# Language-model tower on one core: order of the first loads and weight splits

## The edit

The q weights are loaded ahead of the three tables; the loads of k, v and o wait until the gathered rows have landed. On DVE the statistics, the aggregate and the normalisation of batch 0 stand before the split of the q weights, xt before the split of the k weights, and the split of w_o stands in slot 1, behind the low part of the values, instead of in slot 0, behind the rope of k.

```diff
@@ -124,12 +124,12 @@
         @block.sync
         def _(sp):
             sp.dma_start(ids[:], a["ids"][0]).then_inc(s["ids_in"], 16)
+            sp.dma_start(wraw["q"], wsrc["q"]).then_inc(s["wq_in"], 16)
             sp.dma_start(ident[:], a["ident"][:, :]).then_inc(s["tables_in"], 16)
             sp.dma_start(mask_f, a["mask"][:, :]).then_inc(s["tables_in"], 16)
             sp.dma_start(rope_k[:], a["rope"][:, :, :]).then_inc(s["tables_in"], 16)
-            for k in "qkv":
-                if k == "v":
-                    sp.wait_ge(s["emb_in"], 16 * TB)
+            sp.wait_ge(s["emb_in"], 16 * TB)
+            for k in "kv":
                 sp.dma_start(wraw[k], wsrc[k]).then_inc(s[f"w{k}_in"], 16)
             sp.dma_start(wraw_o, a["wo"].rearrange("h d m -> d h m")).then_inc(s["wo_in"], 16)
 
@@ -438,14 +438,14 @@
                 if h == 5:
                     normalise2(b - 1, range(2 * half, 2 * half + 2))
 
+            stats_of(0, range(TB))
+            aggregate(0)
+            normalise(0)
             after(dve, "w_hi", 4)
             low_of(w_qkv["q"][1][:], wraw["q"], w_qkv["q"][0][:], "w_lo")
-            stats_of(0, range(TB))
-            aggregate(0)
+            xt(0)
             after(dve, "w_hi", 5)
             low_of(w_qkv["k"][1][:], wraw["k"], w_qkv["k"][0][:], "w_lo")
-            normalise(0)
-            xt(0)
             after(dve, "w_hi", 6)
             low_of(w_qkv["v"][1][:], wraw["v"], w_qkv["v"][0][:], "w_lo")
 
@@ -460,9 +460,6 @@
                         inverse(b, h - 2, 3, 4)
                     if live:
                         rope(b, h, "k")
-                    if isinstance(b, int) and b == 0 and h == 0:
-                        after(dve, "w_hi", 7)
-                        low_of(w_o[1][:], wraw_o, w_o[0][:], "w_lo")
                     if ok(h - 3):
                         after(dve, "o_hi", n - 3 + 1)
                         low_of(oT[1][:], o_ps[:], oT[0][:], "o_lo")
@@ -481,6 +478,9 @@
                         for i, t in enumerate(V_SLOT[h]):
                             after(dve, "v_hi", 2 * TB * b + t + 1)
                             low_of(v[1][:, t, :], proj_ps[i][:], v[0][:, t, :], "v_lo")
+                    if isinstance(b, int) and b == 0 and h == 1:
+                        after(dve, "w_hi", 7)
+                        low_of(w_o[1][:], wraw_o, w_o[0][:], "w_lo")
                     if len(slots) == H and h == 7:
                         xt(b + 1)
                     layernorm2(b, h, 1)
```

## What the kernel has to compute

```python
h = take(weight, token_ids)                       # 8 x 512 tokens, 256 wide
h = h + attn(layernorm(h), w_aq, w_ak, w_av, w_ao)
h = h + ffn(layernorm(h), Wr, W1, b1, W2, b2)     # 8 experts, each takes its top 1024 tokens

def attn(x, w_aq, w_ak, w_av, w_ao):              # 8 heads of 128, causal
    q, k, v = einsum('btm,mhd->bthd', x, w)       # for each of the three weights
    q, k = rope(q), rope(k)
    p = softmax(einsum('bihd,bjhd->bhij', q, k) / 128 - 1e30 * mask)
    return einsum('bihd,hdm->bim', einsum('bhij,bjhd->bihd', p, v), w_ao)
```

## Where the time went without the edit

| what | value |
|---|---|
| time, median of 3 runs | 1289.47 us (1289.21 to 1291.32) |
| the profiled execution: time, span | 1292.28 us, 1290.4 us |
| busy share of the span | PE 89%, PEld 76%, DVE 71%, ACT 47%, POOL 58% |
| mean granted clock of TensorE, of full speed | 0.959 |
| issue to landing: in_wq, in_wk, in_wv, in_wo (1 MB each) | 6.1, 9.6, 4.9, 8.5 us |
| issue to landing: in_ident (64 KB) | 2.1 us |

### Its profile

One profiled execution on the slowest core, in us unless ns is written; L12 is line 12 of the kernel. 1 busy time (PEld: TensorE's weight loads), 2 busy tenths in 40 slices (PEclk: granted clock), 3 DMA queues, 4 the chain that ended last, 5 costly groups with the idle time before them and its releaser, 6 DMA issues. The chain is left out here.

```text
span 1290.4 us, 21944 instructions
## 1 busy us (share of the span) xinstructions
PE 1146.1 (89%) x7255; PEld 982.8 (76%) x7255; DVE 913.9 (71%) x1980; ACT 609.0 (47%) x1306; POOL 743.0 (58%) x783
## 2 busy tenths in 40 slices
PE   3899999999999999999999988015999999999995
PEld 2688887888878878878878863004999999999994
DVE  5788888898898898998988853775555555554422
ACT  3455555545545545545555543102554554554541
POOL 3676686676776766775766630006644844844425
PEclk9999999999999999999999999556999999999997
DMA  5000100100100100100000001304423523523212
GB/s 183 1 18 1 38 30 0 37 28 0 41 24 0 41 24 0 41 24 33 28 5 33 18 1 34 106 0 133 111 37 100 129 38 99 129 37 99 34 17 33
DMA packets 42170, 57.60 MB, mean 45 GB/s; under 512 B 8896, under 2 KB 34944, under 8 KB 41984
## 3 DMA queue, kind: packets, MB, share of 16 engines
q0 software_dynamic: 13824, 21.24, 9.1%
q1 hardware_dynamic: 28288, 35.58, 8.2%
HBM read 35.71 MB, written 16.91 MB: 41 GB/s over the span
## 5 line engine op out<-in xcount | busy, mean ns | idle before, releaser
L1125 DVE TENSOR_TENSOR hT_lo<-hid,hT_hi 128x512 fp32r<-128x512 f32 x128 | 89.2, 698 | 179.1 <-ACT hT_hi L1243 166.2
L268 ACT ACTIVATE prob<-bank,row_min 128x512 f32<-128x512 f32 (+3 forms) x256 | 135.9, 531 | 112.7 <-DVE row_min L389 112.6
L199 POOL TENSOR_SCALAR prob<-prob,row_inv 128x512 f32<-128x512 f32 (+3 forms) x256 | 134.5, 536 | 68.4 <-DVE row_inv L393 66.9
L1241 ACT ACTIVATE hid<-up,b_e 128x512 f32<-128x512 f32 x128 | 88.0, 688 | 155.0 <-PE up L1308 141.7
L339 DVE TENSOR_TENSOR pT_lo<-bank,pT_hi 128x384 fp32r<-128x384 f32 (+1 forms) x192 | 114.4, 596 | 50.2 <-ACT pT_hi L248 50.1
L949 POOL DMA_INDIRECT got<-routed_rows,tokens x64 | 86.3, 1349 | 103.4 <-DVE tokens L1119 84.9
L212 POOL TENSOR_TENSOR kT_lo<-k_cos,kT_hi 128x512 fp32r<-128x512 f32 x64 | 82.4, 1288 | 78.1 <-ACT kT_hi L248 78.1
L248 ACT ACTIVATE oT_hi<-bank 128x512 fp32r<-128x512 f32 x64 | 38.3, 599 | 185.7 <-PE bank L519 175.7
L206 POOL TENSOR_TENSOR q_cos<-q_cos,q_sin 128x512 f32<-128x512 f32 x64 | 82.3, 1286 | 55.4 <-DVE q_sin L376 55.2
L969 POOL DMA_INDIRECT out<-y,tokens x64 | 103.8, 1622 | 17.3 <-issue 14.8
L389 DVE TENSOR_REDUCE row_min<-bank 128x1 f32<-128x512 f32 (+3 forms) x256 | 112.6, 481 | 0.2
(11 more groups left out here) (196 smaller groups left out, 3853.0 us busy)
## 6 DMA issues: line engine op xcount, KB each, us to landing
raw<-in_w SPq DMA_DIRECT2D x16, 1024.0 KB
emb_res<-emb SPq DMA_DIRECT2D x8, 512.0 KB, 3.7
out<-h SPq DMA_DIRECT2D x8, 512.0 KB, 3.0
routed_rows<-x SPq DMA_DIRECT2D x8, 512.0 KB
x<-in_wq SPq DMA_DIRECT2D x1, 1024.0 KB, 6.1
x<-in_wk SPq DMA_DIRECT2D x1, 1024.0 KB, 9.6
x<-in_wv SPq DMA_DIRECT2D x1, 1024.0 KB, 4.9
x<-in_wo SPq DMA_DIRECT2D x1, 1024.0 KB, 8.5
```

The costliest lines, as they stand in the source:

```text
L199: nc.gpsimd.tensor_scalar(pr, pr, row_inv[:, h % 2, k:k + 1], 1.0, ALU.mult, ALU.mult).then_inc(s["norm_done"], 1)
L268: nc.scalar.activation(prob[:, h % 2, col:col + w], s_ps[bk][:, pc:pc + w], ACT.Exp, bias=row_min[:, h % 2, k:k + 1], scale=-1.0, accum_ou ...
L1125: nc.vector.tensor_tensor(out, in_, hi.bitcast(F32), ALU.subtract)\
L1241: nc.scalar.activation(hid[:, t % 2, :], up_ps[t % 2][:], ACT.Gelu, bias=bias)
```

## Forecast, written ahead of the run

TensorE bounds the long body (89% busy), but DVE, the rows' landing and the clock set the first 50 us, where the change acts. Sum: 1289.5 less about 0.9, thus 1288.6 us, range 1286.8 to 1290.7.

## Timing with the edit

The edit hardly moved the run time (-0.42%).

The changed kernel takes 1285.41 us (median of 5 runs, 1283.94 to 1286.61) where the kernel before takes 1291.25 us (median of 5, 1289.21 to 1291.88): a ratio of 0.9958, 95% interval 0.9943 to 0.9973. It is about 5.8 us faster. The profiled execution of the changed kernel has a span of 1284.8 us, that of before 1290.4 us.

A forecast was written before the change was run, and what follows sets the result against it.

The forecast's parts named there:

- The landing of the rows: Start of the kernel: without the k weights on the DMA engines, gathered rows land at about 10.3 us instead of 12.82.
- The head, from landing to first rope product: First batch: layer norm about 2.4 us earlier, xt ends near 20.9, two splits at 25.5; about 0.9 us gained.
- Slot 0: w_o split leaves the path to v_lo; projection of slot 1 starts at about 32.8 instead of 35.31, 2.5 us early.
- Slot 1: w_o split between v_lo and the last minimum pays back 1.0 to 2.1 of 2.5 us; 0.3 to 1.4 left.
- The clock: First projection of slot 1: TensorE idle shortens from 2.95 to about 1.5 us, which may add 1 us of gain.
- the slow rival: Rows land hardly earlier, late k weights hold ACT, slot 1 split delays softmax 3.4 us: about 1292.5 us; slower 0.05.

## Review

### Why the prediction was wrong in size and range

The prediction said 0.9 us faster, in a range down to 1286.8 us, with 0.82 for no difference above 0.2%. It came out at 1285.41 us, 5.8 us faster, and 6.3 us faster in a second comparison.

The main cause of the measured outcome is the head: the first layer norm ends 4.5 us earlier and the first rope product 3.2 us earlier. With the loads and DVE's head order changed and the w_o split left in slot 0, the kernel took 1287.30 us against 1290.19 us, 2.9 us less (interval 1.5 to 4.0). It takes both parts: the loads alone took 1291.34 us, as DVE stood before the normalisation waiting for k weights, and the order alone 1288.47 us. The other half of the outcome, 2.6 to 3.1 us by the ratios, came with the place of the w_o split, and of that the profiles fix only 0.5 us.

- **The landing of the rows.** Estimated at 10.3 us in place of 12.82, measured 10.13. Right.
- **The head, from landing to first rope product. This step failed:** "the layer norm moves up by about 2.4 us", and with it "about 0.9 us gained at the first rope". The layer norm moved 4.5 us and the rope product 3.2. The missing term is GpSimd's addition of epsilon, which was taken over at the 1.97 us that it had before. It had them only because DVE subtracted two 1 MB tiles beside it; with nothing of that kind on DVE it takes 0.24 us. That is 1.73 of the 2.1 us by which the layer norm was forecast too late; the forecast end of xt, 20.9 us, was late by the same amount (18.9 measured), and the two splits behind it carried this to the rope product. With the q split put back beside the root, and all else as in the changed kernel, the addition took 1.97 us again and the first rope product came 1.48 us later. The loads were not the reason: in that run they lay as in the changed kernel, and with the old loads and DVE's new order the addition took 0.24 us.
- **Slot 0.** The projection of slot 1 was to gain another 1.6 us beyond the head, as the 3.40 us split leaves the slot; it gained 1.55 (4.75 less 3.20). Right, and the second value product sets it, as said.
- **Slot 1.** 1.0 to 2.1 us were to be paid again for the split there. From the first rope product to the first head output it is 31.63 us, in place of 32.11 with the split in slot 0 and full clock, so both slots together gave 0.48 us and 1.1 of the 1.55 us were paid. Right on this path, at the cheap end: DVE's split began first and took 2.28 us, and GpSimd's k_lo took the wait (2.88 us in place of 1.29).
- **The clock, which the sum left out.** It "may add 1 us", but the forecast of 0.9 us has no term for it. The size was fair for one execution: in the profile of before the first projection of slot 1 ran at the lower clock, and that cost 1.27 us. The reason given, that idle TensorE shortens, is not borne out. With the loads alone and with the order alone TensorE idled 2.96 us at the same place and kept full clock, while with the w_o split in slot 1 alone it fell at 42 to 44 us, where the last gaps of TensorE were 1.17 and 0.53 us.
- **The base and the slow rival.** The sum started from 1289.5 us, the median of three runs; five gave 1291.25, and 27 others 1290.19. The 1292.5 us of the way to slower has no working behind it: 1289.5 and a full 3.4 us would be 1292.9. Of its conditions one came true and cost nothing: ACT stood 3.51 us idle for the k weights and began their high part at 15.19 us, in place of 12.65, but DVE came to the k split only at 18.82 us. The rows landed early, and the split in slot 1 took 2.28 us.

The part that the profiles fix is thus 3.20 + 0.48 = 3.7 us. The measured 5.8 (interval 3.5 to 7.4) holds it barely, the repeated 6.3 us (4.1 to 7.6) does not. The two first profiles add to it what only one execution had: 1.27 us of clock in slot 1 and 1.46 us of waiting for a token list in that of before, and against them twice 0.5 us of clock in that of changed. The second profile of the changed kernel lacks 1.6 us of lower clock at the router, which the seven others have.

What gave the rest in the medians stays open. The measured gains of the kernels with the w_o split in slot 1 exceed what their profiles fix (1.5 for 0.3 us with that move alone, 4.35 for 2.2 us with the q split beside GpSimd, 5.8 and 6.3 for 3.7 us with the whole change). Those with the split in slot 0 lie within 0.5 us of it (the loads alone 1.15 slower for 1.0, the order alone 1.7 faster for 1.3, both together 2.9 for 3.2). The mean granted clock of the recorded executions leans the same way: 0.9606 over 27 with the split in slot 1, 0.9593 over 72 with it in slot 0, though the first five of the changed kernel had 0.9598. By an estimate, 0.0013 of 1285 us at most is 1.7 us. That the lower clock comes less often with the split in slot 1 is thus likely and not shown, and no run shows why it should.

### What to carry to other kernels

A duration read from the old trace is a cost under the old neighbours. Before it is carried into the new order, see what runs beside it: the addition of 512 numbers that took 1.97 us beside a subtraction and 0.24 us without was a wait in disguise, and the forecast missed 1.73 us by taking it for work. And loads that come in another order pay only if the engines' own orders let the early data through: the rows that landed 2.7 us early gained nothing while DVE stood at the k split. Last, a single profile of each kernel does not settle a difference of 1 to 2 us here, as two profiles of one kernel differed by 0.90 us in one place and 1.6 us in another.

### What was not expected of the hardware

**GpSimd waits for a whole DVE subtraction, and the other way round.** The addition took 1.97 us beside a subtraction of two tensors in on-chip memory (in the kernel before, with the w_o split alone moved, and with the q split put beside it) and 0.24 us without (in the five other profiles). The w_o split took 3.40 us when GpSimd's q_lo was already under way, and GpSimd's k_cos, issued during the split, 3.32 us; where the split came first it took 2.28 us. The Trainium skill says in "SBUF — State Buffer", section "SBUF: two separate sides", that a DVE operation with two inputs in that memory and a GpSimd operation that reads it take one shared pair of ports in turn: who starts first keeps it for the whole instruction. These traces agree: the addition beside the q split ended at 14.38 us, just behind the subtraction of 12.04 to 14.30. The rope products, with one input in the matmul banks, did not hold it: q_cos on GpSimd kept 1.28 us beside them.

**The lower clock falls in different places in executions of one kernel.** Each stretch had 0.50 of full speed, 1.2 GHz, in its middle. Between the first rope product and the first head output five such stretches cost 1.27, 0.60, 0.90 us and, twice at 40 to 48 us, nothing. The idle time ahead did not decide it: about 2.96 us of idle TensorE ahead of the first projection of slot 1 went with a fall in two profiles (the kernel before, and the changed one with the w_o split in slot 0) and with none in two (the loads alone, DVE's order alone).

**A granted clock of 1.00 does not prove full pace at the start.** In all eight profiles the first projection of the batch begins with matmuls that start 0.43 us apart, as those in the stretches at the lower clock do, seven of its twelve at the least and all twelve in the first profile of the changed kernel; the later ones start 0.23 us apart. The granted clock of those windows reads 1.00. All kernels have it, and the first rope product waits for DVE, so it does not bear on the comparison.
